# A fused LayerNorm, expert and causal attention layer: score banks in two pairs, one exponential for two heads, three banks for the maxima

## The edit

Ring A goes from four banks to three. The score banks go from three to four and are counted in pairs: p = 0 always uses pair 0, p = 1 pair 1, so a scores step waits for the exponential of the same p in the set before. One exponential reads both banks of a pair, up to 128 x 1024, and writes the two heads' places in the buffer. The copies of the step "pick", at the start of the block, are joined in the same way. A batch's number of fills of ring A is a multiple of three, and the bank of a step no longer depends on the batch. COUNTS and the order of the steps stay as they are. The eight banks of PSUM are all used before and after (4 + 3 + 1, then 3 + 4 + 1).

```diff
--- before.py
+++ after.py
@@ -1354,11 +1354,13 @@
 
     def __init__(self, seg, ring, filled, highs, per_batch, b):
         self.seg, self.ring, self.filled, self.highs = seg, ring, filled, highs
+        assert per_batch[0] % ring.depth == 0, per_batch
+
         again = (per_batch[0] * b, per_batch[1] * b) if seg.fill_first else (0, 0)
         self.first, self.high_first = seg.fill_first + again[0], seg.high_first + again[1]
 
     def bank(self, step):
-        return (self.first + self.seg.fill_place[step]) % self.ring.depth
+        return (self.seg.fill_first + self.seg.fill_place[step]) % self.ring.depth
 
     def fill(self, pe, step):
 
@@ -1543,7 +1545,7 @@
         sb = lambda n, sh, d: ctx.enter_context(nc.sbuf_tensor(n + "_a", sh, d))
         ps = lambda n, sh: ctx.enter_context(nc.psum_tensor(n + "_a", sh, F32))
         sem = lambda n: c.sem(n + "_a")
-        bankA, bankB, bankO = ps("bankA", [P, 4, BANK]), ps("bankB", [P, 3, BANK]), ps("bankO", [P, 1, BANK])
+        bankA, bankB, bankO = ps("bankA", [P, 3, BANK]), ps("bankB", [P, 2, 2, BANK]), ps("bankO", [P, 1, BANK])
         m1, xin, xres, att = en.moments, en.xin, en.xres, en.att
         g_.xT = feed.w1_in
         xT_hi, xT_lo = sb("aT_hi", [P, KC, T], F32R), sb("aT_lo", [P, KC, T], F32R)
@@ -1566,7 +1568,7 @@
         k_rows = nc.dram_tensor("k_rows", (NS, 2 * D, G, T), F32).ap()
 
         A_filled, B_filled = sem("A_filled"), sem("B_filled")
-        ringA, ringB, ringO = Ring(sem("A_free"), 4), Ring(sem("B_free"), 3), Ring(sem("O_free"), 1)
+        ringA, ringB, ringO = Ring(sem("A_free"), 3), Ring(sem("B_free"), 2), Ring(sem("O_free"), 1)
         filled, padded, chosen, picked = sem("filled"), sem("padded"), sem("chosen"), sem("picked")
         x_loaded, an_ready, w_ready = en.x_loaded, en.an_ready, en.w_ready
         res_loaded, hi_ready = sem("res_loaded"), sem("hi_ready")
@@ -1611,11 +1613,6 @@
         def score_bank(g, b, i, p):
 
             return len(STACK) + 2 * (N * nth(g, b) + i) + p
-
-        def bank_of(n, x):
-
-
-            return (2 * n + x) % ringB.depth
 
         def heads(x):
 
@@ -1708,7 +1705,7 @@
                     elif kind == "weigh" and crosses(a[1]):
 
                         g, i = a
-                        ringB.wait_emptied(pool, 2 * score_bank(g, b, i, 1) + 1)
+                        ringB.wait_emptied(pool, score_bank(g, b, i, 1))
                         pool.sem_inc(pool_steps, 1)
                         pool.affine_select(out=ex[:, i % NX, :, 0:P], in_=ex[:, i % NX, :, 0:P], compare_op=ALU.is_ge,
                                            fill=0.0, base=0, pattern=[[0, G], [1, P]],
@@ -1773,11 +1770,11 @@
                         n = STACK.index(step)
                         pe.wait_ge(chosen, 1)
                         A.wait_emptied(pe, ("qk", 4, half))
-                        ringB.wait_free(pe, 2 * n + 1)
+                        ringB.wait_free(pe, n)
                         cut = slice(half * HALF, (half + 1) * HALF)
                         for p in range(2):
-                            pe.matmul(bankB[:, bank_of(n, p), :], pick[:, 2 * which, p, :], qk_hi[:, cut], start=True, stop=False)
-                            last = pe.matmul(bankB[:, bank_of(n, p), :], pick[:, 2 * which + 1, p, :], qk_lo[:, cut], start=False, stop=True)
+                            pe.matmul(bankB[:, n % 2, p, :], pick[:, 2 * which, p, :], qk_hi[:, cut], start=True, stop=False)
+                            last = pe.matmul(bankB[:, n % 2, p, :], pick[:, 2 * which + 1, p, :], qk_lo[:, cut], start=False, stop=True)
                         last.then_inc(B_filled, 1)
                     elif kind == "v":
                         k = A.fill(pe, step)
@@ -1826,18 +1823,17 @@
                         if p == 0 and kt == 0:
                             pe.wait_ge(top_in, tops_of(g, half, b))
                         q0 = half * HALF + cols(i)
-                        n = score_bank(g, b, i, p)
-                        ringB.wait_free(pe, 2 * n + 1)
+                        ringB.wait_free(pe, score_bank(g, b, i, p))
                         for x in range(2):
                             _, rows = heads(x)
-                            last = pe.matmul(bankB[:, bank_of(n, x), 0:HALF - cols(i)], sk[rows, slot(g, b), p, kt * P:(kt + 1) * P],
+                            last = pe.matmul(bankB[:, p, x, 0:HALF - cols(i)], sk[rows, slot(g, b), p, kt * P:(kt + 1) * P],
                                              sq[rows, slot(g, b), p, q0:(half + 1) * HALF], start=True, stop=True)
                         last.then_inc(B_filled, 1)
                     elif kind == "weigh":
 
                         g, i = a
                         half, kt = SETS[i]
-                        ringB.wait_emptied(pe, 2 * score_bank(g, b, i, 1) + 1)
+                        ringB.wait_emptied(pe, score_bank(g, b, i, 1))
                         if i == 0:
                             pe.wait_ge(padded, 3)
                         if crosses(i):
@@ -1904,25 +1900,22 @@
                         half, which = a
                         n = STACK.index(step)
                         act.wait_ge(B_filled, n + 1)
-                        for p in range(2):
-                            to = (sq, sk)[which][:, 0, p, half * HALF:(half + 1) * HALF]
-                            if which:
-                                last = act.activation(to, bankB[:, bank_of(n, p), :], ACT.Identity, bias=ones_row[:])
-                            else:
-                                last = act.activation(to, bankB[:, bank_of(n, p), :], ACT.Copy)
-                            ringB.emptied(last)
+                        to = (sq, sk)[which][:, 0, :, half * HALF:(half + 1) * HALF]
+                        if which:
+                            last = act.activation(to, bankB[:, n % 2, :, :], ACT.Identity, bias=ones_row[:])
+                        else:
+                            last = act.activation(to, bankB[:, n % 2, :, :], ACT.Copy)
+                        ringB.emptied(last)
                         if step == STACK[-1]:
-                            ringB.wait_emptied(act, 2 * n + 1)
+                            ringB.wait_emptied(act, n)
                             act.sem_inc(picked, len(STACK))
                     elif kind == "scores":
                         g, i, p = a
                         act.wait_ge(B_filled, score_bank(g, b, i, p) + 1)
                         if p == 0 and not (seg is HEAD and i < NX):
                             act.wait_ge(ex_used, N * nth(g, b) + i - NX + 1)
-                        for x in range(2):
-                            ringB.emptied(act.activation(ex[:, i % NX, 2 * x + p, 0:HALF - cols(i)],
-                                                         bankB[:, bank_of(score_bank(g, b, i, p), x), 0:HALF - cols(i)],
-                                                         ACT.Exp, scale=SCALE))
+                        ringB.emptied(act.activation(ex[:, i % NX, p:G:2, 0:HALF - cols(i)],
+                                                     bankB[:, p, :, 0:HALF - cols(i)], ACT.Exp, scale=SCALE))
                     elif kind == "sums":
                         g, half = a
                         act.wait_ge(ex_used, N * nth(g, b) + LAST[half] + 1)
```

## The program it belongs to

```python
x = x + 0.5 * ffn(layernorm(x))        # 8 experts, each takes its top 256 tokens of a batch
x = x + attn(layernorm(x))
x = x + 0.5 * ffn(layernorm(x))

# attn, H = 16 heads, d = 16
h = x @ W1 + b1                         # q, k, v of every head
w = einsum('bhqd,bhkd->bhqk', q, k) / d ** 0.5
w = softmax(w * mask - (1.0 - mask) * 1e6, axis=-1)
a = einsum('bhqk,bhkd->bhqd', w, v)
return a @ Wp + bp
```

## Baseline

| | us |
|---|---|
| median of 3 runs | 1689.46 |
| lowest, highest | 1681.73, 1690.34 |
| the profiled execution's own time | 1679.56 |
| span of the profile | 1677.8 |
| TensorE matmul busy | 1477.9 (88%) |
| VectorE busy | 1125.3 (67%) |
| ScalarE busy | 910.7 (54%) |
| exponentials of the scores, ScalarE (768 instructions) | 335.3 |
| reductions of the maxima, VectorE (576 instructions) | 361.1 |
| score matmuls, TensorE (768 instructions) | 172.3 |

### Its profile

How to read it: one execution, slowest core, us unless ns; L and a number is a source line. 1 busy time by engine, 2 the same in 40 slices (tenths; PEclk the granted TensorE clock), 3 DMA queues, 4 the chain that set the end, 5 groups by cost and what they waited for, 6 DMA issues and landing times. The chain is left out here.

```text
span 1677.8 us, 30493 instructions
## 1 busy us (share of the span) xinstructions
PE 1477.9 (88%) x11040; PEld 1076.3 (64%) x11040; DVE 1125.3 (67%) x2980; ACT 910.7 (54%) x2098; POOL 488.5 (29%) x453
## 2 busy tenths in 40 slices
PE   3489999999987888978888888988778999999996
PEld 2378899999964444444445444543347888999996
DVE  7677765567636687677767776777747777656661
ACT  1165665676641665545655466436537665656663
POOL 2123544554440121101211121112112443554453
PEclk8589999999997999998999799979779999999998
DMA  6344645555423343335333334323005544545552
GB/s 227 116 152 114 149 118 131 116 156 136 89 26 64 85 92 70 65 82 139 64 64 89 103 74 80 64 65 86 26 14 175 142 120 114 122 101 141 116 126 26
DMA packets 102595, 169.50 MB, mean 101 GB/s; under 512 B 11056, under 2 KB 83632, under 8 KB 99504
## 3 DMA queue, kind: packets, MB, share of 16 engines
q1 hardware_dynamic: 77872, 133.46, 29.3%
q0 software_dynamic: 24576, 34.10, 11.9%
HBM read 121.91 MB, written 49.55 MB: 102 GB/s over the span
## 5 line engine op out<-in xcount | busy, mean ns | idle before, releaser
L1923 ACT ACTIVATE expo_a<-bankB_a 128x512 f32<-128x512 f32 (+3 forms) x768 | 335.3, 490 | 289.0 <-PE bankB_a L1833 280.8
L2018 DVE TENSOR_REDUCE pieces_a<-bankA_a 128x1 f32<-128x512 f32 (+2 forms) x576 | 361.1, 684 | 75.6 <-PE bankA_a L1813 73.7
L1162 DVE TENSOR_TENSOR h_lo<-act_f,h_hi 128x512 fp32r<-128x512 f32 x256 | 177.0, 691 | 230.1 <-ACT h_hi L1117 229.3
L1115 ACT ACTIVATE act_f<-up 128x512 f32<-128x512 f32 x256 | 155.3, 607 | 281.5 <-PE up L1005 280.6
L1022 PE MATMUL down<-w_hi,h_hi 128*128 128x256 f32 x1024 | 293.5, 287 | 0.0
L1022 PE MATMUL down<-w_lo,h_hi 128*128 128x256 f32 x1024 | 289.3, 282 | 0.0
L1022 PE MATMUL down<-w_hi,h_lo 128*128 128x256 f32 x1024 | 289.2, 282 | 0.0
L1713 POOL TENSOR_SCALAR_AFFINE_SELECT expo_a<-expo_a 128x512 f32<-128x512 f32 x128 | 81.6, 639 | 541.4 <-ACT expo_a L1923 541.4
L1833 PE MATMUL bankB_a<-sq_a,sk_a 64*128 64x512 f32 (+3 forms) x768 | 172.3, 444 | 52.6 <-ACT expo_a L1923 50.8
L1005 PE MATMUL up<-xs_hi,w_hi 128*128 128x512 f32 x512 | 209.7, 410 | 4.3 <-DVE xs_lo L1140 3.7
L1156 DVE TENSOR_TENSOR w_lo<-w_in,w_hi 128x256 fp32r<-128x256 f32 x480 | 181.8, 420 | 32.1 <-ACT w_hi L1082 32.0
(11 more groups left out here) (243 smaller groups left out, 2105.4 us busy)
## 6 DMA issues: line engine op xcount, KB each, us to landing
w_in<-in_L_ffn_w_dram SPq DMA_DIRECT2D x60, 1024.0 KB, 5.7
table<-row_n SPq DMA_DIRECT2D x8, 1056.0 KB, 5.7
row_n<-x SPq DMA_DIRECT2D x8, 1024.0 KB, 12.5
sq_a<-q_rows SPq DMA_DIRECT2D x30, 256.0 KB, 5.5
sk_a<-k_rows SPq DMA_DIRECT2D x30, 256.0 KB, 7.9
xin<-in_L_attn_x_dram SPq DMA_DIRECT2D x4, 1024.0 KB, 9.4
out_dram<-row_n SPq DMA_DIRECT2D x4, 1024.0 KB, 6.5
q_rows<-qk_hi_a SPq DMA_DIRECT2D x15, 256.0 KB
```

Source lines behind the costliest of these rows:

```text
L1115: act.activation(act_f[:, j % 2, :], up[:, j % 2, :], ACT.Gelu)
L1162: dve.tensor_tensor(h_lo[:, k % HR, :], act_f[:, j % 2, :], h_hi[:, k % HR, :].bitcast(F32), ALU.subtract).then_inc(h_ready, 1)
L1923: ringB.emptied(act.activation(ex[:, i % NX, 2 * x + p, 0:HALF - cols(i)], bankB[:, bank_of(score_bank(g, b, i, p), x), 0:HALF - cols(i)], ...
L2018: ringA.emptied(dve.tensor_reduce(to.rearrange("p h q -> p q h"), bankA[:, k, :].rearrange("p (q h n) -> p q h n", q=len(qts), h=len(ps)), ...
```

## A guess before measuring

The prediction took TensorE to bound the attention block, so only its waits count. 40 us gained less 26 and 3 us lost gave 11 us gained, from 1689 to about 1678 us, range 1658 to 1704.

## On the chip

Change in run time: +2.8%.

The changed kernel took 1738.29 us in the median of its runs, against 1687.49 us for the kernel before in the same comparison. The ratio is 1.0276, 95% interval 1.0236 to 1.0315. Two of the five executions of the changed kernel (1757.55 and 1764.37 us) were slower than the others and stand outside the ratio; the first profile was taken of one of them. In a second comparison on another occasion the ratio was 1.0351 (1.0284 to 1.0418). The change costs 2.8 to 3.5%.

The account below looks back on a forecast made before the run.

Parts of the forecast that it names:

- TensorE bounds the block; ScalarE's saving is worth nothing: Attention block: TensorE's matmuls are busy 90.6 of 100 us, so time ScalarE saves by joining exponentials is off the path.
- The gain: Second scores step of a set: with two fixed pairs, nearly all of TensorE's 41.0 us wait for exponentials goes, 40 us.
- The cost: Pairs of maxima closely following another wait for VectorE's reduction: 60 to 65 places at 0.42 us, 26 us, plus 3 us.
- The strongest way to the other side: VectorE falls behind at products and merges; all 96 places cost 0.5 us, existing waits double: 27 us slower, 1716 us; slower 0.25.

## Afterwards

### Why the prediction was wrong

The forecast was a gain of 11 us, 1678 us, range 1658 to 1704. The kernel took 1738.29 us, ratio 1.0276, and 1.0351 in a second comparison.

**The main cause** is the bank taken from the ring of the maxima. With that alone (three banks for the maxima, score banks and exponentials as before) the kernel took 1783.79 us, ratio to the kernel before 1.0569. In the changed kernel TensorE waited 121 us for reductions, before 31 us. The waits cost a second time through the clock: the same matmuls of the attention block took 688 us instead of 659, at a mean granted clock of 0.86 instead of 0.92. Idle time net of the score waits that vanished, 39 us, and longer matmuls, 29.6 us, are the 68 us by which the two profiles differ (the medians of the two comparisons differ by 50.8 and 56.6 us, as the profiled execution of the kernel before was a quick one).

**TensorE bounds the block; ScalarE's saving is worth nothing.** Right. The changed kernel with each head's exponential by itself took 1739.31 us, ratio 1.0275, no different. In the changed kernel ScalarE's exponentials had shrunk from 335 to 301 us, and it did not matter.

**The gain: two pairs of score banks remove 40 us of TensorE's waits.** These waits did vanish: 50.8 us over the whole block (the forecast read them over 700 us of 770), none after. But they did not become time gained as the sum had it. With three banks for the maxima alone TensorE waited 89 us for reductions and 38 us for exponentials; with the pairs added it waited 121 us and nothing, and its idle time stayed at 157 and 155 us. The 37 to 46 us that the pairs gave back there (1783.79 to 1747.19 or 1738.29) go with shorter matmuls, 688 instead of 726 us at a mean clock of 0.86 instead of 0.84; why the clock was better is open. With reductions that read only a quarter of their columns, which leaves out computation, the changed kernel (1655.14 us) was 8 us slower than the kernel before (1646.93 us), with 46 us less of waits for exponentials and 56 us more for reductions. Score pairs beside four banks for the maxima would take nine banks and were not tried.

**The cost: 60 to 65 places at 0.42 us, and 3 us more.** This term failed, in the number of places and in the price of one. The kind of place was right: six in a group, where only a scores step or nothing lies between two pairs of maxima. But the forecast struck out a third of them because the vanishing score wait had held TensorE there as long; in the changed kernel TensorE waited for a reduction at every one, 90 in the 15 groups that have maxima between their scores and twelve in the block's opening, where the first maxima stand without scores between them, for 104 us in all (in the kernel before 37 times, for 20 us; with three banks for the maxima alone 93 times, for 82 us).

For a price the forecast took the shift of the second pair's start against the kernel before, in which a wait of another kind often stood between the two, and it left out the 0.18 us from the end of a reduction to TensorE's next matmul. What TensorE pays once that one is gone is the whole round trip: its last pair to VectorE, one reduction, and back, less what it has to do meanwhile. In the changed kernel this is 0.63 to 1.37 us at the six places of one group; here is the longest of them (start, duration, instruction, idle before):

```profile
798.55 0.75 DVE L1998 SCALAR_TENSOR_TENSOR qk_lo_a<-bankA_a,bqk,qk_hi_a 128x512 fp32r<-128x512 f32 x1 [1.62 <-ACT qk_hi_a L1897]
799.22 2.63 DVE L2011 TENSOR_REDUCE pieces_a<-bankA_a 128x4 f32<-128x512 f32 x4
800.04 0.50 PE L1810 MATMUL bankA_a<-sk_a,sq_a 63*128 63x256 f32 x4 [1.37 <-DVE pieces_a L2011]
```

Here VectorE, which runs in order, first had to end the low part of a query and key product, which itself had waited for ScalarE; so the wait is the longest of the six. The term was put at 26 + 3 = 29 us and measured 121 - 31 = 90 us: 58 us with the bank alone taken away, and 32 us more once no score wait stood in front. Shortening every reduction by 0.40 us shortened the waits by as much (0.87 to 0.47 us at one place) and no more there: over the block 74 us of the 121 were left, since the way to VectorE and back stays.

**A term was missing: the clock.** The forecast had every matmul as long as before. In the changed kernel an 8 us stretch with four such waits, TensorE busy for 5.06 us at a granted clock of 1.00, was followed by 8 us at 0.53. In the kernel before, the same stretch had 6.51 us busy (6.29 us in the group after), and the clock stayed at 1.00 behind it. Read at the last sets of all 15 groups that have maxima in them, the 8 us behind were at a clock of 1.00 in 11 groups before, in 3 in the changed kernel, and in 14 with the spare matmuls told of below; so the fall often follows such gaps, but not each time. In a slow stretch (a granted clock of 0.50) a matmul of 512 columns follows the one before it after 0.42 us, outside it after 0.23 us, the two levels of the clock, 1.2 and 2.4 GHz. By the Trainium skill ("TensorE: Matmul & The Clock Gate", Part 1) the clock is gated between 1.2 and 2.4 GHz by how busy the engine has been, and its section "A second HAM failure mode" tells of a kernel that cycles through PSUM banks and whose short pauses make the gate swing; the trace agrees with both. The rows are start and duration, first in the slow stretch, then behind it, in the changed kernel:

```profile
792.37 0.63 PE L1724 MATMUL bankA_a<-aT_lo_a,wqk_hi 128*128 128x512 f32 x1
792.79 0.60 PE L1725 MATMUL bankA_a<-aT_hi_a,wqk_lo 128*128 128x512 f32 x1
...
793.48 0.40 PE L1724 MATMUL bankA_a<-aT_lo_a,wqk_hi 128*128 128x512 f32 x1
793.71 0.39 PE L1725 MATMUL bankA_a<-aT_hi_a,wqk_lo 128*128 128x512 f32 x1
```

That the gaps are what lowers the clock was tried: with two spare matmuls of 512 columns ahead of the second pair at each place where at most one scores step lies between two pairs, everything else as changed, the kernel took 1678.86 us, 68 us less than the changed kernel beside it (1747.19 us) and 0.54% less than the kernel before (ratio 0.9946). TensorE was about as long without real work (97 us idle and 54 us spare work, against 155 us idle), but the real matmuls took 618 us instead of 688, at a mean clock of 0.97 instead of 0.86. That is also above the 0.92 of the kernel before, so the 68 us are what filling the gaps gives, and not all of it is loss that the change had brought; of the loss itself the two profiles give 29.6 us to the clock. Whether spare matmuls would help the kernel before too was not tried.

**The strongest way to the other side**, VectorE falling behind with every place at 0.5 us and 1716 us in all, came nearer: the direction was right, and VectorE's falling behind at a query and key product is what the 1.37 us place shows. It too was short in the price of a place and lacked the clock. In the two profiles 90 us for the waits, less 51 us for the gain, and 30 us for the clock make up the difference.

### What to carry to other kernels

When a ring loses a bank, price each place where the new bound binds at the whole round trip to the consumer (issue to start, its work, the consumer's earlier work in order, and back) less what the producer can do meanwhile; don't take the shift against a schedule in which another wait stood at the same place. Of two waits in series on one engine, removing one exposes the other, so they have to be summed together. Then add the clock: where TensorE's gaps of about a microsecond come close together, the matmuls behind them may run at half the clock, and a few spare matmuls into a bank that is about to be overwritten can cost nothing and win that back, as they did here.

### What the runs showed of the hardware

The clock can take a larger share than the waits: with ring A alone cut to three banks, 68 us of the 109 us in its profile were longer matmuls, at a mean granted clock of 0.84 over the block instead of 0.92. Adding matmuls that compute nothing (54 us of them) made the changed kernel 3.9% faster (1747.19 to 1678.86 us). And a reduction of 512 columns by VectorE takes 0.66 to 0.69 us, but with three banks a pair of maxima in the last sets of a group starts 1.26 to 1.34 us after the pair before it (582.18 to 583.44 and 586.35 to 587.69 us in the changed kernel's timeline): the reduction of the bank that it waits for is half of that.
